# A decoder layer's attention: score maxima turned into rows by matmuls, selections in head order, one rows by small DMAs

## What was changed

The maxima stay in a tile of eight bf16 columns for each head and query tile: four columns of a 4 x 4 identity pattern and three of maxima. Four matmuls per head with this tile as the stationary operand and the identity as the moving one write rows 96 to 102 of PSUM, the tile rows and the maximum rows of the query operand, and these are copied straight into it: by ScalarE for the first group (two heads at a time), by VectorE for the others (one head in each of four slots, through one PSUM bank). The transpose and the DMA go. The selections of the first group come in another order, with value tiles between its heads. The last two projection units use banks 6 and 7; the 14 front units of the second group use two banks instead of three. The key one rows are loaded by six DMAs from a small tile instead of being set by GpSimd. ScalarE's weight loads and looks are spread over other steps. The core of the diff:

```diff
+        sp.wait_ge(m.ones, NO + 2)
+        sp.wait_ge(y_ad, 4)
+        for rows, first in zip(m.K, (0, CK)):
+            for o in range(MASKED, MR):
+                sp.dma_start(rows[o:o + 1, :, :], m.one_rows[:, first:first + rows.shape[2]]).then_inc(m.one_ld, 16)
...
+        gp.memset(m.first_rows[:, :, :], 0.0).then_inc(pool, 1)
+        gp.wait_ge(pool, 13)
+        for i in range(NO):
+            gp.memset(m.first_rows[:, i::NO, i:i + 1], 1.0).then_inc(m.ones, 1)
+        gp.wait_ge(m.ones, NO)
...
-        for rows in m.K:
-            gp.memset(rows[TR:MR, :, :], 1.0).then_inc(m.ones, 1)
-        gp.wait_ge(m.ones, 1)
-        gp.memset(m.K[0][TR:MR, :, M:CK], 0.0).then_inc(m.ones, 1)
-        gp.wait_ge(m.ones, 3)
+        gp.memset(m.one_rows[:, :], 1.0).then_inc(m.ones, 1)
+        gp.wait_ge(m.ones, NO + 1)
+        gp.memset(m.one_rows[:, M:CK], 0.0).then_inc(m.ones, 1)
+        gp.wait_ge(m.ones, NO + 2)
...
-    BANK = (4, 5, 0, 1, 4, 5, 4, 5)
+    BANK = (4, 5, 0, 1, 4, 5, 6, 7)
...
-    sel_plan = [(h, n, first, cols) for h in range(HG) for n, first, cols in ((0, 0, CK), (2, 0, 512))]
-    sel_plan += [(h, n, 0, 512) for h in range(HG) for n in (4, 5)]
+    def early_keys(h):
+        return [(h, 0, 0, CK), (h, 2, 0, 512)]
+
+    def queries_and_late_keys(h):
+        return [(h, 4, 0, 512), (h, 5, 0, 512)]
+    sel_plan = sum([early_keys(h) for h in range(3)], []) + queries_and_late_keys(0) + queries_and_late_keys(1)
+    sel_plan += early_keys(3) + queries_and_late_keys(2) + queries_and_late_keys(3)
     v_mm = sem("v_matmul_done")
...
-        m.load_max_rows(sp, 0)
...
+        second_part(act, 4)
         selected(act, 0)
-        selected(act, 1)
-        second_part(act, 4)
-        selected(act, 2)
         second_part(act, 5)
-        for i in range(3, m.selections):
+        for i in range(1, 10):
             selected(act, i)
-        for n in range(4, 10):
+        for n in range(4, 6):
+            v_copy(act, n)
+        for i in range(10, 14):
+            selected(act, i)
+        for n in range(6, 8):
+            v_copy(act, n)
+        for i in range(14, 16):
+            selected(act, i)
+        for n in range(8, 10):
             v_copy(act, n)
         first_part(act, 6)
         first_part(act, 7)
-        second_part(act, 6)
-        second_part(act, 7)
 
...
-        for i in range(2 * HG):
+        for i in range(6):
             select(pe, i)
 
-    def queries_and_late_keys(pe, h):
-        for i in range(2 * HG + 2 * h, 2 * HG + 2 * h + 2):
+    def selections(pe, first, last, values):
+        pe.wait_ge(v_cp, values)
+        for i in range(first, last):
             select(pe, i)
 
-    def late_values(pe):
-        pe.wait_ge(sel_cp, len(sel_plan))
-        for n in range(4, 10):
+    def late_values(pe, first, last, selected):
+        pe.wait_ge(sel_cp, selected)
+        for n in range(first, last):
             v_tile(pe, n)
 
     def late_queries_and_keys(pe):
+        pe.wait_ge(v_cp, len(v_plan))
         for n in range(6, 8):
             qk_tile(pe, n)
-    m.queries_and_late_keys, m.late_values, m.late_queries_and_keys = queries_and_late_keys, late_values, late_queries_and_keys
+    m.select_rows, m.late_values, m.late_queries_and_keys = selections, late_values, late_queries_and_keys
...
-    M3 = area.take("minus_max_parts", [P, 3, HG * NO], BF16)
-    MT = area.take("minus_max_rows", [3 * HG * NO, P], BF16)
...
-    bank_of = [i % 6 if i < NU else (0, 1, 6)[i % 3] if i < NU + FRONT else i % 2 for i in range(NG * NU)]
+    bank_of = [i % 6 if i < NU else i % 2 for i in range(NG * NU)]
...
-    load_slots = [(0, si) for si in range(4, NSP)] + [(1, si) for si in range(NSP)] + [(2, si) for si in range(NSP)]
-    LOAD_DURING = {slot: [i] for i, slot in enumerate(load_slots[0:len(WEIGHT_PIECES)])}
-    LOOK_DURING = {(1, si): [ACT_PIECES[si - 4]] for si in range(4, 8)}
+    load_slots = [(0, si) for si in (4, 8, 9)] + [(n, si) for n in (1, 2) for si in (0, 1, 2, 3, 8, 9)] + [(3, si) for si in range(7)]
+    LOAD_DURING = {slot: [i] for i, slot in enumerate(load_slots)}
+    LOOK_DURING = {(1, si): ACT_PIECES[(si - 2) // 2] for si in range(2, NSP)}
     HALF_OUT = (3, 3)
 
-    def load_max_rows(sp, n):
-        sp.wait_ge(mt_rd, n + 1)
-        sp.dma_start(Q[MASKED:MR, HG * n:HG * n + HG, :].rearrange("o h (i l) -> o (h i) l", l=P),
-                     MT[:, :]).then_inc(mr[n], 16)
-    m.load_max_rows = load_max_rows
-
     def sync(sp):
-        for n in range(1, NG):
-            load_max_rows(sp, n)
+        pass
 
...
+        for pr in range(2):
+            act.wait_ge(rows_mm, pr + 1)
+            act.activation(Q[TR:MR, 2 * pr:2 * pr + 2, :], m.ps[TR:MR, 2 + 2 * pr:4 + 2 * pr, :], ACT.Copy).then_inc(first_cp, 1)
+        for n in range(6, 8):
+            m.second_part(act, n)
...
+        def round_piece(i):
+            name, first, last = WEIGHT_PIECES[i]
+            rounded, raw = m.weights[name]
+            act.wait_ge(m.looked["act"], ACT_PIECES.index(i) + 1)
             act.activation(rounded[:, first:last, :], raw[:, first:last, :], ACT.Copy).then_inc(m.rounded["act"], 1)
...
-                for i in LOOK_DURING.get((n, si), ()):
-                    look(i)
+                if (n, si) in LOOK_DURING:
+                    (look, round_piece)[si % 2](LOOK_DURING[(n, si)])
...
+            parts = [m.first_rows[:, :, NO + o] for o in range(3)]
+            if n:
+                v.wait_ge(rows_mm, 2 + HG * (n - 1))
             v.wait_ge(mx, n * 5 + 1)
-            v.tensor_copy(M3[:, 0, :], negm[:, :]).then_inc(mx, 1)
+            v.tensor_copy(parts[0], negm[:, :]).then_inc(mx, 1)
             v.wait_ge(mx, n * 5 + 2)
-            v.tensor_tensor(rst[:, :], negm[:, :], M3[:, 0, :], ALU.subtract).then_inc(mx, 1)
+            v.tensor_tensor(rst[:, :], negm[:, :], parts[0], ALU.subtract).then_inc(mx, 1)
             v.wait_ge(mx, n * 5 + 3)
-            v.tensor_copy(M3[:, 1, :], rst[:, :]).then_inc(mx, 1)
+            v.tensor_copy(parts[1], rst[:, :]).then_inc(mx, 1)
             v.wait_ge(mx, n * 5 + 4)
-            v.tensor_tensor(M3[:, 2, :], rst[:, :], M3[:, 1, :], ALU.subtract).then_inc(mx, 1)
-
-        def max_rows(n):
-            v.wait_ge(mt_tr, n + 1)
-            if n:
-                v.wait_ge(mr[n - 1], 16)
-            v.tensor_copy(MT[:, :], m.ps[0:3 * HG * NO, 7, 0:P // 2].bitcast(BF16)).then_inc(mt_rd, 1)
-
-        v.wait_ge(m.pool, 12)
+            v.tensor_tensor(parts[2], rst[:, :], parts[1], ALU.subtract).then_inc(mx, 1)
+
+        def max_rows(n, h):
+            v.wait_ge(rows_mm, 2 + HG * (n - 1) + h + 1)
+            v.tensor_copy(Q[TR:MR, HG * n + h, :], m.ps[TR:MR, 7, :]).then_inc(rows_cp, 1)
+
+        v.wait_ge(m.pool, 13)
+        v.wait_ge(m.ones, NO + 2)
...
-        max_rows(0)
...
-                if slot == rows_slot(n) and n + 1 < NG:
-                    max_rows(n + 1)
+                if n + 1 < NG and slot in range(rows_slot(n), rows_slot(n) + HG):
+                    max_rows(n + 1, slot - rows_slot(n))
...
-        def max_rows(n):
-            pe.wait_ge(mx, n * 5 + 5)
-            if n >= 2:
-
-                pe.wait_ge(o_rd, n - 1)
-            nc.tensor.transpose(m.ps[0:3 * HG * NO, 7, 0:P // 2].bitcast(BF16),
-                                M3[:, :, :].rearrange("p a b -> p (a b)"), m.ident_bf[:, :]).then_inc(mt_tr, 1)
+        def first_max_rows():
+            pe.wait_ge(mx, 5)
+            for h in range(HG):
+                for i in range(NO):
+                    mm = nc.tensor.matmul(m.ps[TR:MR, 2 + h, P * i:P * i + P], m.first_rows[:, NO * h + i, 0:MR - TR],
+                                          m.ident_bf[:, :], start=True, stop=True, tile_position=(0, TR))
+                if h % 2:
+                    mm.then_inc(rows_mm, 1)
+
+        def max_rows(n, h):
+            if h:
+                pe.wait_ge(rows_cp, HG * (n - 1) + h)
+            else:
+                pe.wait_ge(mx, n * 5 + 5)
+                if n >= 2:
+
+                    pe.wait_ge(o_rd, n - 1)
+            for i in range(NO):
+                mm = nc.tensor.matmul(m.ps[TR:MR, 7, P * i:P * i + P], m.first_rows[:, NO * h + i, 0:MR - TR],
+                                      m.ident_bf[:, :], start=True, stop=True, tile_position=(0, TR))
+            mm.then_inc(rows_mm, 1)
 
         def scores(n, si, pr):
             kt, rows, off = steps[si]
-            if si == 0 and pr == 0:
-                pe.wait_ge(mr[n], 16)
+            if n == 0 and si == 0:
+                pe.wait_ge(first_cp, pr + 1)
+            if n and si == 0 and pr == 0:
+                pe.wait_ge(rows_cp, HG * n)
...
-            if kt == 0 and n:
-                pe.wait_ge(o_cp, n)
+            if kt == 0:
+                pe.wait_ge(*((o_cp, n) if n else (m.r1, m.units)))
...
-        m.queries_and_late_keys(pe, 0)
+        m.select_rows(pe, 6, 10, 4)
+        pe.wait_ge(m.sel_cp, 8)
         for h in range(HG):
```

(76 more changed lines are left out.)

## What the kernel has to compute

```
x = layernorm(x + conv(x))            # long convolution, x: 4 x 1024 x 256
x = layernorm(x + attention(x, ctx))  # below
x = layernorm(x + ffn(x))             # gated ternary-weight layers, 256 -> 1024 -> 1024 -> 1024 -> 256

def attention(x, mem):                # 16 heads of 16, mem: 154 rows
    q = x @ Wq; k, v = split(concat(mem, x) @ Wkv)
    dots = q @ k.T * 16 ** -0.5       # per head; masked where key > query + 154
    return softmax(dots) @ v @ Wout + bout
```

## Where the time went without the edit

| | before |
|---|---|
| median of 3 runs | 320.87 us (320.56 to 322.23) |
| profiled execution, its own time | 320.33 us |
| span of its slowest core | 318.6 us |
| spans of the eight cores | 311.9 to 318.6 us |
| TensorE busy | 250.6 us (79%) |
| VectorE busy | 193.7 us (61%) |
| ScalarE busy | 137.0 us (43%) |
| mean granted TensorE clock, slowest core | 0.875 |

### One profiled run, no edit

The page is one execution under the profiler, slowest core; times in us unless marked ns, Lnnn a source line. Parts: engine busy times, 40 slices in busy tenths (PEclk is TensorE's granted clock), DMA queues, the critical chain, the costliest instruction groups (busy, mean ns, idle before and its releaser), DMA issues.

```text
span 318.6 us, 5486 instructions; the slowest of 8 cores (311.9 to 318.6 us)
## 1 busy us (share of the span) xinstructions
PE 250.6 (79%) x2158; PEld 155.5 (49%) x2158; DVE 193.7 (61%) x434; ACT 137.0 (43%) x236; POOL 88.2 (28%) x106
## 2 busy tenths in 40 slices
PE   3744656668979679949859999885997999899990
PEld 3613426455429223313313432254765887688880
DVE  1859999953595835836756889965245591121026
ACT  4020352575513454517795769755462211021121
POOL 8995083032000511101102112200361334042211
PEclk9977595599997857977977999997897999999997
DMA  6231005006342324863654750000000000000001
GB/s 165 75 96 38 4 3 28 1 18 168 109 89 85 139 80 113 207 233 135 206 194 137 242 152 2 0 3 2 1 4 2 0 0 0 4 0 0 2 0 67
DMA packets 13464, 22.33 MB, mean 70 GB/s; under 512 B 3418, under 2 KB 9626, under 8 KB 13434
## 3 DMA queue, kind: packets, MB, share of 16 engines
q10 hardware_dynamic: 4672, 11.78, 12.1%
q1 hardware_dynamic: 7674, 9.90, 11.5%
q0 software_dynamic: 1088, 0.22, 1.5%
HBM read 18.94 MB, written 3.13 MB: 69 GB/s over the span
## 4 chain that ended last, share of the span: by engine, by line
PE 61%; DVE 14%; ACT 8%; DMA 7%; issue 6%; ACTq 1%; POOL 0%; DVEq 0%
PE psum L1613 19%; PE psum L1234 7%; PE psum L1251 7%; PE psum L1666 6%; PE psum L1204 5%; DMA q_rows<-minus_max_rows 5%; PE psum L781 3%; DVE reward_of_first_tiles L403 3%; PE psum L562 2%; PE psum L1702 2%; DVE x L1126 2%; DMA d_fa_reward_by_group<-in_conv_rows 2%; ACT probabilities L1076 2%; PE psum L793 2%; PE psum L825 2%
## 5 line engine op out<-in xcount | busy, mean ns | idle before, releaser
L1076 ACT ACTIVATE probabilities<-psum 128x1024 f32<-128x1024 f32 (+3 forms) x72 | 51.1, 740 | 38.2 <-PE psum L1234 37.1
L1126 DVE CUSTOM_DVE_ANT_0 x<-psum,causal_mask 128x410 bf16<-128x410 f32 x64 | 39.7, 633 | 18.7 <-PE psum L1204 18.4
L1129 DVE TENSOR_REDUCE max_partial<-psum 128x1 f32<-128x512 f32 (+1 forms) x48 | 29.7, 618 | 15.4 <-PE psum L1204 14.9
L1025 POOL TENSOR_SCALAR_AFFINE_SELECT probabilities<-probabilities 128x256 f32<-128x256 f32 x32 | 14.0, 439 | 83.9 <-ACT probabilities L1076 83.9
L1204 PE MATMUL psum<-k_rows_early,q_rows 100*128 100x154 bf16 (+2 forms) x128 | 33.0, 316 | 5.0 <-DVE max_partial L1126 2.1
L1234 PE MATMUL psum<-q_rows,k_rows_early 103*128 103x512 bf16 (+1 forms) x80 | 26.2, 413 | 8.0 <-DMA q_rows<-minus_max_rows 6.4
L123 POOL TENSOR_TENSOR gated_low<-gated_raw,gated_high 128x512 fp32r<-128x512 f32 x14 | 18.0, 1289 | 48.2 <-DVE gated_high L1570 25.0
L1251 PE MATMUL psum<-probabilities,v_rows 128*32 128x512 f32 (+3 forms) x288 | 30.1, 492 | 0.2
L1613 PE MATMUL psum<-gated_low,h_T_rounded 128*128 128x512 f32 x64 | 26.2, 410 | 2.6 <-POOL gated_low L123 2.4
L1613 PE MATMUL psum<-gelu_low,h_T_rounded 128*128 128x512 f32 x64 | 25.0, 391 | 1.5 <-ACT gelu_raw L1461 1.5
L1204 PEld LDWEIGHTS psum<-k_rows_early,q_rows 100*128 100x128 bf16 x128 | 11.5, 102 | 30.0 <-DVE max_partial L1126 12.6
(11 more groups left out here) (223 smaller groups left out, 537.9 us busy)
## 6 DMA issues: line engine op xcount, KB each, us to landing
h_T_raw<-in_h_T ACTq DMA_DIRECT2D x16, 512.0 KB, 4.6
w_T_raw<-in_w_T ACTq DMA_DIRECT2D x6, 512.0 KB, 9.2
k_scratch<-parts SPq DMA_DIRECT2D x4, 384.0 KB, 5.5
x<-in_x SPq DMA_DIRECT2D x1, 1024.0 KB, 7.2
q_scratch<-parts SPq DMA_DIRECT2D x2, 384.0 KB, 9.3
k_rows_early<-k_scratch SPq DMA_DIRECT2D x3, 252.0 KB
q_rows<-q_scratch SPq DMA_DIRECT2D x3, 192.0 KB
k_rows_late<-k_scratch SPq DMA_DIRECT2D x3, 192.0 KB
```

Of the source, the lines that this page charges most:

```text
L1025: gp.affine_select(out=block, in_=block, compare_op=ALU.is_ge, fill=0.0, base=0, pattern=[[0, 2], [1, P]], channel_multiplier=-1).then_inc ...
L1076: act.activation(PR[:, gs % RPS, pr, :, off:512], m.ps[:, b0:b0 + 2, off:512], ACT.Exp).then_inc(e_dn, 1)
L1126: v.tensor_tensor_reduce(masked[k % 2][:, 0:width], bank, m.mask[:, mask:mask + width], 1.0, LOWEST, ALU.add, ALU.max, mxp[:, h, tiles, c] ...
L1129: v.tensor_reduce(mxp[:, h, tiles, c], bank.rearrange("p (a b) -> p a b", a=number), AX_X, ALU.max).then_inc(red, 1)
```

## Expected

The prediction had TensorE carry the chain, interrupted by two transfers of the maximum rows. Its terms, 2 + 4 + 2.4 + 1.5 + 1 - 4.5 - 1, gave 5.4 us saved: 315.5 us, range 309 to 320.5.

## On the chip

Run time went down by 4.2%.

| | before | changed |
|---|---|---|
| median, same chip | 321.55 us (320.56 to 323.3) | 308.16 us (307.07 to 309.14) |
| ratio | | 0.9583, 95% interval 0.9518 to 0.9648 |
| span of the slowest core | 318.6 us | 307.4 us |
| spans of the eight cores | 311.9 to 318.6 us | 300.6 to 307.4 us |
| TensorE, VectorE, ScalarE busy | 250.6, 193.7, 137.0 us | 251.1, 194.3, 138.5 us |

The engines' totals hardly moved, except GpSimd's, so the gain lies in waits and in the clock.

What follows compares the result with a forecast made beforehand.

Steps and rivals of the forecast that it cites:

- 8.4 us (2 + 4 + 2.4): Attention: credit for removing TensorE's two waits for the maximum rows, 2 and 4 us, plus 2.4 us of low clock.
- 4 + 2.4 us: Ahead of the second group's scores: 4 us for the removed wait, 2.4 us for the low clock behind it.
- the second wait: TensorE waiting for the second group's maximum rows, whose transfer takes 7.41 us ahead of its scores; 4 us credited.
- The first wait: TensorE waiting for the first group's maximum rows, 8.69 us of transfer ahead of its scores; 2 of 2.4 us credited.
- spreading the loads is worth 1 us: ScalarE's weight looks and loads, spread over other steps: 1 us saved.
- the added matmuls cost 4.5 us: TensorE, sixteen added 128-column matmuls per group: at most 7 us in all, charged at 4.5 for smaller operands.
- the copies and their hand-overs cost 1 us: VectorE, four 512-column copies in each of three groups, about 0.52 us each, mostly hidden: 1 us charged.
- the strongest against it: Nine hand-overs: VectorE's queue delays TensorE half a microsecond or more each, clock stays low, 323 us; chance of slower 0.09.
- ahead of the first group's scores 2 us are won: First group: 2 of 2.4 us credited, since ten maximum units of the next group still precede the scores.
- value tiles among the maxima win 1.5 us: Ahead of the first group's scores: value tiles fill TensorE's gaps, 1.26 us in one four-microsecond stretch; 1.5 us credited.

## Afterwards

### Why the prediction had the direction right and the sum wrong

The forecast was 315.5 us, with 309 as the lower end, and the kernel takes 308.16. The main cause of the measured outcome is a part of the change that the forecast priced at 1 us: the spread of ScalarE's weight loads and looks (operations that inspect and round a piece of the weights). With that part alone the kernel before takes 308.06 us, 0.9595 of its time (0.9486 to 0.9705), as much as the whole change. The rest of the change is large gains and a large loss that nearly cancel: 5.2 us from the memsets and about 4.5 from the place of the code, against 11.3 us that the matmul rows (the rows of negated maxima turned by matmuls) lose in passes 0 to 2, from the first product of probabilities and values of the first group of heads to that of the last (74.35 us with them, 63.03 with the spread loads and the rows by DMA). The step that failed is the one that gave 8.4 us to turning the rows by matmuls and 1 us to the loads. That the kernel became faster as forecast is in this respect luck: the part that was to carry the gain loses time, and parts priced at 1 us or at nothing carry it.

- **That the waits for the rows' DMA were the DMA's own, and 8.4 us (2 + 4 + 2.4) hung on turning the rows by matmuls: wrong.** The cost was about right: a wait and a low clock behind it, put at 4 + 2.4 us, and with both nearly gone pass 0 is 5.7 us shorter. But the second wait was made by weight loads. Two loads of 512 KB were issued right ahead of the rows, whose last packets then landed 4.1 to 7.5 us after the issue; with the loads moved to other steps and the rows still by DMA they landed in 1.6 to 3.2 us, and pass 0 fell from 27.51 to 21.80 us, with the clock at 1.00 throughout on the slowest core. With the matmul rows as well it takes 25.33 us. The forecast read the duration of a transfer from its row without asking what else was in the queues, and it took TensorE's waits from the slowest core, 6.4 us; the other cores had 1.7 to 6.0. The first wait, ahead of the first group's scores, is another matter: no weight load was ahead of it. What the matmul rows would have won with the loads left where they were is not known, as no run has the two together.
- **That spreading the loads is worth 1 us: the term that was most mis-sized.** In pass 0, which has loads and no looks, it is worth 5.7 us; in pass 1, where before looks of 1.04 us and loads stood on the chain of waits between the exponentials, 5.0 us (27.29 to 22.27). In pass 1 loads and looks were not tried apart.
- **That the added matmuls cost 4.5 us: near.** Four took 0.39 to 0.40 us on the chain and the first sixteen 0.99, so twelve fours and the sixteen make 5.7 us.
- **That the copies and their hand-overs cost 1 us: mis-sized.** A copy took 0.70 us where the forecast put 0.52; that figure was the part of a maximum that lay on the chain of waits, and the operation itself took 0.69. TensorE waited 5.5 us on the slowest core in seven of the nine hand-overs, plus 0.6 for the maxima themselves. The forecast had named this way, at half a microsecond or more for each, as the strongest against it. In pass 2 one of VectorE's looks at the weights, 1.9 us, stood between two copies: with VectorE's looks begun two steps later pass 2 took 21.26 us in place of 24.33, half of it in TensorE's waits (2.6 to 1.1 us), half with the clock (0.93 to 1.00 on six of the eight cores). With the rows by DMA it takes 18.96.
- **That ahead of the first group's scores 2 us are won: about held, at 1 to 2.2 us.** The way from the context projection to the first probabilities times values took 68.67 and 69.85 us in two runs with the rows of all groups back to DMA, and 67.63 with the matmuls.
- **That value tiles among the maxima win 1.5 us: not seen.** The same way took 68.67 and 69.85 us with the new order and the rows by DMA, and 68.52 to 69.78 with the old order; a gain smaller than this scatter stays open.
- **The one rows had no term.** On GpSimd they were memsets of 9.05 and 7.01 us, and VectorE's two scalar operations on 64 columns, started inside the first, ended 0.1 us after it: 8.23 us against 0.70. With the memsets put back the changed kernel takes 313.36 us, 5.2 more, and the context projection starts at 48.68 us in place of 42.68; the chain of waits then stands on the two operations for 9.04 us and on no work of GpSimd. The chain of waits of the page before had the line, DVE reward_of_first_tiles L403 with 3% of the span, which is far too much for two operations of that size. The Trainium skill, in GPSIMD Engine Reference, section Specifications, says that GpSimd's SBUF interfaces are shared with VectorE, with contention for VectorE's instructions in a two-port mode or with two SBUF inputs; the trace agrees in that the scalar operations took 8.23 us against 0.70 (it does not show their mode), though an operation with two SBUF inputs just ahead of them took 0.23 us under the same memset, so not every such operation is held.
- **The code had no term either.** Before, TensorE stalled 2.2 to 2.8 us on every core two matmuls into the first hidden layer, and the clock was lower around it (0.87 on the slowest core from 235 to 245 us, 0.95 in the next ten; the changed kernel has 1.00 in both stretches). The change moved that branch 121 instructions further down, and the stall is gone: the stretch to the end fell from 80.88 to 76.33 us. 121 idle instructions in the kernel before did the same to that stretch (76.49 us), although at the place where they stood they cost 9.0 us, so that the whole took 324.81 us. With the rows back to DMA and no idle instructions, which puts the branch two instructions further down than before the change, the stall came back one matmul earlier in the layer, at the same place of the program. The Trainium skill, in Runtime: NRT & Kernel Launch, section Instruction fetch mechanics, says that a taken branch whose target is not in the fetched window stalls for the fetch; the trace agrees in so far as a 16 KB instruction transfer runs from 238.81 to 239.73 us, inside the stall from 238.69 to 241.07 us. That the stall waits for this transfer is not shown, as others like it start at 235.58 and 242.22 us; that it hangs on the place of the code is.

What the parts sum to, by stretches: 5.4 us to the context projection, 2.2 to the first probabilities times values, 2.2 and 2.6 in passes 0 and 1, less 5.4 in pass 2 and 0.2 in pass 3, and 4.6 in the hidden layers, 11.3 in all before rounding, against 11.8 between the median spans. So the stretches in which the forecast had put all of its gain gave 1.3 us of them. Turning the rows by matmuls did not pay once the loads were out of the way: with the rows by DMA and the rest of the change kept, the kernel takes 305.83 us, 2.3 less than the changed one (ratios to the kernel before 0.9511 and 0.9583, with intervals that overlap), and 63.2 us in passes 0 to 2 against 74.35, although the code stall of the hidden layers is back in it (82.44 us from the first hidden layer to the end).

### What to carry to other kernels

A transfer of a few kilobytes that takes 7 us on the chain is to be asked first what was issued just ahead of it; moving the large loads by a few steps may be worth more than doing without the transfer. A short operation with a duration ten times that of its like, as VectorE's here under a memset of GpSimd, is a line to follow even where the change has another aim. When instructions are added ahead of a branch, later stages can move by microseconds for no reason of their own, so compare kernels by stages, and settle a part's worth by running it alone.

### What the runs showed of the hardware that was not expected

- VectorE's scalar operations on 128 x 64 in SBUF took 8.23 us as a pair under a 9.05 us memset of GpSimd and ended 0.1 us after it; an operation with two SBUF operands just ahead of them (9.30 us, 0.23 us long) ran at its usual pace under the same memset, and the four that read PSUM took 2.48 us under the next memset, as without one (1.29 for two).
- Idle instructions on TensorE are dear: 121 of them, with waits long met, started 0.106 us apart, 12.8 us in all, and lengthened the stretch by 9.0 us; the rest fell into a wait.
- The stall after a branch showed also where the branch landed two instructions from its place before: 82.44 us to the end, against 76.2 to 76.5 in all kernels with the branch of the changed one. It had moved with the code by one matmul.
